# Expert blocks of a decoder: w2 and output bias copied by DMA into a ring of four buffers instead of read in place

**Profile.** One profiled execution on the slowest core, in us unless ns is written; L12 is line 12 of the kernel. 1 busy time (PEld: TensorE's weight loads), 2 busy tenths in 40 slices (PEclk: granted clock), 3 DMA queues, 4 the chain that ended last, 5 costly groups with the idle time before them and its releaser, 6 DMA issues. The chain is left out here.

```text
span 1480.6 us, 42906 instructions
## 1 busy us (share of the span) xinstructions
PE 1178.3 (80%) x12673; PEld 867.2 (59%) x12674; DVE 927.4 (63%) x2737; ACT 665.1 (45%) x1552; POOL 622.7 (42%) x724
## 2 busy tenths in 40 slices
PE   2699999999999999889952895598999424099997
PEld 1466666666666666666642785366666213088886
DVE  6578787877676666666564453577675665255554
ACT  2244444455555566556610442255556101055543
POOL 6323323323232333223127575434231247667776
PEclk9999999999999999999955898799999555599999
DMA  4644453444545555555261332545551153334443
GB/s 113 70 53 50 51 53 46 54 56 56 58 55 57 66 72 77 68 76 67 35 195 50 52 50 53 89 61 66 63 67 25 52 172 100 79 55 54 54 55 37
DMA packets 196518, 98.41 MB, mean 66 GB/s; under 512 B 26578, under 2 KB 192930, under 8 KB 196368
## 3 DMA queue, kind: packets, MB, share of 16 engines
q1 hardware_dynamic: 171408, 83.20, 37.4%
q0 software_dynamic: 19920, 11.36, 5.8%
q10 hardware_dynamic: 5040, 1.98, 0.6%
HBM read 27.84 MB, written 19.98 MB: 32 GB/s over the span
## 5 line engine op out<-in xcount | busy, mean ns | idle before, releaser
L293 DVE TENSOR_REDUCE attn_mx<-attn_ps_s 128x4 f32<-128x512 f32 x512 | 347.1, 685 | 185.8 <-PE attn_ps_s L499 181.6
L423 ACT ACTIVATE attn_pt<-attn_ps_t 128x512 f32<-128x512 f32 x512 | 306.6, 599 | 338.2 <-PE attn_ps_t L517 228.8
L499 PE MATMUL attn_ps_s<-kst,qst 126*128 126x128 bf16 x2048 | 206.6, 225 | 53.4 <-DMA kst<-attn_kp 51.0
L528 PE MATMUL attn_ps_o<-attn_pt,v 128*32 128x128 f32 x4096 | 221.9, 289 | 14.9 <-ACT attn_pt L423 12.8
L499 PEld LDWEIGHTS attn_ps_s<-kst,qst 126*128 126x128 bf16 x2048 | 150.4, 100 | 125.3 <-issue 53.4
L517 PE MATMUL attn_ps_t<-qst,kst 128*128 128x128 bf16 x2048 | 202.5, 222 | 0.0
L1037 ACT ACTIVATE ffn_hid<-ffn_ps_h,ffn_W 128x128 f32<-128x128 f32 x468 | 135.0, 369 | 148.5 <-PE ffn_ps_h L981 145.6
L270 POOL TENSOR_SCALAR attn_vareps<-attn_stat 128x2 f32<-128x2 f32 x48 | 10.6, 222 | 399.2 <-DVE attn_stat L373 399.2
L517 PEld LDWEIGHTS attn_ps_t<-qst,kst 128*128 128x128 bf16 x2048 | 147.6, 99 | 33.4 <-issue 2.1
L918 POOL DMA_INDIRECT out<-ffn_yb,ffn_xb x78 | 127.0, 1629 | 59.0 <-issue 51.5
L989 PE MATMUL ffn_ps_y<-ffn_W,ffn_hid 128*128 x936 | 132.5, 285 | 12.1 <-ACT ffn_hid L1037 4.5
(11 more groups left out here) (185 smaller groups left out, 1933.9 us busy)
## 6 DMA issues: line engine op xcount, KB each, us to landing
qst<-attn_qp SPq DMA_DIRECT2D x384, 64.0 KB
kst<-attn_kp SPq DMA_DIRECT2D x384, 64.0 KB
ffn_xb<-rows SPq DMA_DIRECT2D x117, 65.0 KB, 1.9
ffn_W<-in_F_w SPq DMA_DIRECT2D x2, 2048.0 KB, 10.0
ffn_W<-in_F_w SPq DMA_DIRECT2D x16, 256.0 KB, 5.1
X<-in_x SPq DMA_DIRECT2D x16, 128.0 KB, 3.4
qst<-attn_mpT SPq DMA_DIRECT2D x128, 8.0 KB
attn_xn<-in_ctx SPq DMA_DIRECT2D x16, 128.0 KB, 4.7
```

The costliest lines, as they stand in the source:

```text
L293: dve.tensor_reduce(mx[:, s, HB * c:HB * (c + 1)], ps_s[:, c % 2, :].rearrange("q (h k) -> q h k", h=HB), AX.X, ALU.max).then_inc(s_max, 1)
L423: nc.scalar.activation(pt[:, c, :], ps_t[:, c % 2, :], ACT.Exp).then_inc(p_ready, 1)
L499: op = pe.matmul(ps_s[:, c % 2, j * P:(j + 1) * P], qst[0:ROWS_MAX, slot, h, s * P:(s + 1) * P], kst[0:ROWS_MAX, slot, h, s * P:(s + 1) * ...
L528: op = pe.matmul(ps_o[32 * j:32 * (j + 1), c, :], v1[:, slot, s, HB * c + j, :], pt[:, c, j * P:(j + 1) * P], start=True, stop=True, tile_ ...
```

**Old kernel.**

| what | value |
|---|---|
| median of 3 runs | 1487.01 us (1484.35 to 1491.02) |
| the profiled execution | 1482.47 us, span of its trace 1480.6 us |
| TensorE matmul busy | 1178.3 us (80%) |
| VectorE busy | 927.4 us (63%) |
| ScalarE busy | 665.1 us (45%) |
| GpSimd busy | 622.7 us (42%) |
| output matmuls, L989 | 936 records, 132.5 us, mean 285 ns |
| blocks of layer 1, 1310 to 1470 us: TensorE busy | 151.72 us of 160 |
| the same stretch: granted TensorE clock, DMA share | 1.00, 0.43 (55 GB/s) |

**Reference program.**

```python
# layer 0: one expert per token, capacity 640, relu, weight top_prob
hdn = relu(einsum('ecd,edf->ecf', buf, w1) + b1[:, None, :])      # d = 128, f = 512
eout = einsum('ecf,efd->ecd', hdn, w2) + b2[:, None, :]
...
# layer 1: two experts per token, gelu, weight from a softmax of the two best logits
y = gelu(xf @ W1e + b1e, approximate=False) @ W2e + b2e
acc = acc + ge[:, None] * y
```

**Patch.** A ring `w2` of four buffers (128 x 640 float32, w2 and bias of one expert) is added. For each block SyncE, after it has issued the fetch of the block's rows, waits until the block four earlier has its bias added, reads the expert's number and issues a DMA from `W2` to the ring, both in SBUF. TensorE and VectorE read the ring and no longer read the expert's number for the output. SyncE also waits for the resident weights once before the first block.

```diff
+    RW = 4
...
+        w2 = sb("w2", [P, RW, FF + P])
...
+            sync.wait_ge(e_in, 16 * (NE + 3))
             sync.wait_ge(scattered, 16 * K * NSEQ)
 
             def body(sync, b, t, lap):
...
                 at = sync.value_load(source_i[0:1, bass.ds(b, 1)], min_val=0, max_val=EMPTY)
                 sync.dma_start(xb[:, t, :], rows_dram[bass.ds(at, SLOTS)]).then_inc(xb_in[t], 16)
+                wait(sync, y_biased, b - RW + 1)
+                settle(sync, passed_sync)
+                e = sync.value_load(expert[0:1, bass.ds(b, 1)], min_val=0, max_val=NE - 1)
+                sync.dma_start(w2[:, t % RW, :], W2[:, bass.ds(e, 1), :].rearrange("p e c -> p (e c)")).then_inc(w2_in[t % RW], 16)
...
-            def output(b, t):
-                e = pe.value_load(expert[0:1, bass.ds(b, 1)], min_val=0, max_val=NE - 1)
+            def output(b, t, use):
+                wait(pe, w2_in[t % RW], use, unit=16)
                 wait(pe, h_ready, (b + 1) * FC)
                 wait(pe, y_biased, b - 1)
                 for c in range(FC):
-                    op = pe.matmul(ps_y[:, t % 2, 0:P], hid[:, t % 2, c, :], W2[:, bass.ds(e, 1), c * P:(c + 1) * P].rearrange("p e c -> p (e c)"),
+                    op = pe.matmul(ps_y[:, t % 2, 0:P], hid[:, t % 2, c, :], w2[:, t % RW, c * P:(c + 1) * P],
                                    start=c == 0, stop=c == FC - 1)
...
             def output(b, t):
-                e = dve.value_load(expert[0:1, bass.ds(b, 1)], min_val=0, max_val=NE - 1)
                 wait(dve, y_done, b + 1)
                 y = yb[:, t, :]
-                dve.tensor_tensor(y, ps_y[:, t % 2, 0:P], W2[:, bass.ds(e, 1), FF:].rearrange("p e c -> p (e c)"), ALU.add).then_inc(y_biased, 1)
+                dve.tensor_tensor(y, ps_y[:, t % 2, 0:P], w2[:, t % RW, FF:], ALU.add).then_inc(y_biased, 1)
```

More of the change, by code:

```diff
@@ L803, in ffn_stage @@
         y_out = [sem(f"y_out{k}") for k in range(RB)]
-        btr_done, bT_ready, w1_ready = sem("btr_done"), sem("bT_ready"), sem("w1_ready")
+        btr_done, bT_ready, w1_ready, w2_in = sem("btr_done"), sem("bT_ready"), sem("w1_ready"), [sem(f"w2_in{k}") for k in range(RW)]
         h_done, h_ready, y_done, y_biased, y_ready = (sem(k) for k in ("h_done", "h_ready", "y_done", "y_biased", "y_ready"))
@@ L997, in body @@
                 if b_on(b, 2):
-                    output(b - 2, (t - 2) % RB)
+                    output(b - 2, (t - 2) % RB, lap * (RB // RW) + (t - 2) // RW + 1)
             blocks(pe, body, pe.Fori)
@@ L1002, in _ @@
             for b in (BLOCKS - 2, BLOCKS - 1):
-                output(b, b % RB)
+                output(b, b % RB, b // RW + 1)
         @block.scalar
```

**Outcome.** The kernel now needs 5.8% more time.

| | before | after |
|---|---|---|
| median of four runs each | 1487.32 us | 1576.22 us |
| ratio after / before, 95% interval | | 1.0579 [1.0531, 1.0627] |
| the profiled execution; span of its trace | 1482.47; 1480.6 us | 1568.42; 1566.5 us |
| first transpose to last scaling, layer 0 (39 blocks) | 88.6 us | 116.3 us |
| the same, layer 1 (78 blocks) | 178.0 us | 234.3 us |

The kernel became 5.8% slower. One of the four runs after the change (1596.79 us) was in a slower state of the chip, and the ratio leaves it out. Of the 85.9 us between the two spans, 27.7 + 56.3 = 84.0 us lie in the expert blocks. The times of a layer run from the start of its first transpose on TensorE to the start of its last scaling on VectorE (L1209 before, L1215 after). A distance is that of the scalings of two neighbouring blocks, as the mean over a stretch.

A forecast was written before the change was run, and what follows sets the result against it. SyncE's in-order issuing, with a shortened prefetch, was to hold the period near 2.6 us. 80 x 0.35 + 37 x 0.35, about +41 us, less overlap gave +36 us: 1523 us, range 1472 to 1565.

The forecast's parts named there:

- TensorE gives back at most 0.30 us in each looped block, 24 us in all: 80 looped expert blocks: taking the read and indexed operand off TensorE saves at most about 0.30 us each, 24 us.
- SyncE becomes what sets the pace: Expert blocks: the added read, register work and issue make SyncE, issuing in order, need more time per block than TensorE.
- SyncE needs 2.4 to 2.7 us per looped block, taken as 2.6: Looped blocks: SyncE's row fetch, 1.5 us, plus w2 copy, 0.9 to 1.2 us; period near 2.6 us.
- The 37 blocks written out lose 0.35 us each, 13 us, as SyncE needs 2.1 to 2.4 us there: Blocks ahead of the loop: row fetch 1.20 us plus w2 copy 0.9 to 1.2 us; 37 x 0.35 us lost.
- The prefetch, shortened by the ring of four, also holds the period: Row fetches in expert blocks: prefetch falls from eight blocks to about four, helping hold the period near 2.6 us.
- The sum, +36 us: Whole kernel: 80 x 0.35 + 37 x 0.35 = about +41 us, less some overlap at the ends.
- The way to the other side: Looped blocks: SyncE's read overlaps, copies land in time, TensorE's period drops 0.2 us, 1471 us; over 0.5% faster had chance 0.22.

**Why the prediction missed the size.**

Main cause of the outcome: SyncE's own instructions. For every block it has to issue two transfers with a read of an index each, which takes it 2.80 us inside a lap of the loop and 3.02 us on average over the laps; TensorE, which needed 2.29 us before and could have run at 1.90 us, then waits for its rows. With each copy cut from 640 to 16 columns the kernel took 1567.1 us, against 1576.2 us with the change and 1487.3 us before, so it is not the bytes in the main; with the read of the copy's expert number, its register work and its check taken away and all bytes copied it took 1502.0 us; with no copies per block, 1457.5 us.

The steps of the prediction, each followed by what the runs showed:

- **TensorE gives back at most 0.30 us in each looped block, 24 us in all.** Right in kind and a little small. Without copies the loops ran at 1.90 to 1.96 us, 0.33 to 0.39 us per block less than before, and the kernel 30 us faster.
- **SyncE becomes what sets the pace.** Right. Its waits fell from 53.2 us in 160 us to 0.8 us in 200 us, and the chain that ended last runs through its lines.
- **SyncE needs 2.4 to 2.7 us per looped block, taken as 2.6.** This step failed; the mechanism was right and the term too small. The row fetch was put at 1.5 us, an average over whole laps, and took 1.45 us inside a lap. The w2 copy was put at 0.9 to 1.2 us and took 1.36 us: its issue alone is 0.505 us, against 0.346 us for the row fetch, the read with register work, check and the gaps between them is another 0.73 us, and its wait with gaps the remaining 0.12 us. To this come 3.02 - 2.80 = 0.22 us per block from the first half of each lap of eight blocks. There SyncE spends about 0.8 us more at the first block, where the loop turns, and 0.3 to 0.4 us more at each of the next three, with two register instructions more and longer reads. The looped blocks so lost 3.02 - 2.29 = 0.73 us each, not 0.35, which is 58 us instead of 28. The loss is a small difference of two large times, so 14% too little for SyncE made it less than half.
- **The 37 blocks written out lose 0.35 us each, 13 us, as SyncE needs 2.1 to 2.4 us there.** Too small as well. SyncE's row fetches in the first eight blocks of layer 1 stood 2.78 us apart on average. The prediction took the row fetch's share from the 1.20 us between two transposes; SyncE's own fetches stood 1.29 us apart there before the change. The first eight blocks went from 2.11 to 2.69 us each. With 84.0 us in the expert blocks, some 26 us are left for the written-out blocks and the start of each layer.
- **The prefetch, shortened by the ring of four, also holds the period.** Not seen: SyncE waited 0.8 us of 200 for a ring buffer, and the rows landed 1.9 us after their issue. The ring begins to hold SyncE only once its own work is cut: with the read taken away it waited 5.5 us of 100 for a buffer.
- **The sum, +36 us.** Measured +89 us: the loss was rightly named and came out 2.5 times as large.
- **The way to the other side, where SyncE's read is cheap and the kernel takes 1471 us.** The read is 0.27 us by its own row, but with what belongs to it, it takes 0.73 us, and taking it away gave back 74 us.

Page and case: the Trainium skill's "Perfetto Trace Analysis", in "What 'DMA-bound' means", names as one kind of bound the issuing sequencer, to be known by a track that is solid DMA slices. Here the sequencer is the bound while its two DMA slices fill 0.346 + 0.505 = 0.85 us of 2.80 us; the rest are reads, register work, semaphores and the gaps between them.

**What to carry to other kernels.**

Moving a dynamic read from a compute engine to the issuing engine was paid in full here, as that engine issues in order and was close to the block's period. In such a case add up its instructions, read, register work, checks, waits, issue and the turn of the loop, from the views by line, and compare the sum with the period, before counting bytes. Its time per block without waits, taken from the start of a stage where no buffer has to come free, was a lower bound: 2.6 us in most of those blocks, against 2.80 us inside a lap and 3.02 us on average over the laps. To tell issue from traffic, keep the instructions and shrink the bytes, then keep the bytes and drop an instruction.

**What the runs showed of the hardware.**

The issue of a 128-row copy inside SBUF took 0.50 us with 64 bytes per row as with 2560 bytes, and 0.47 us with a fixed source; a row fetch from DRAM, 128 x 520 bytes, took 0.35 us.

A read of one index by SyncE took 0.27 us in the median. With the change the first read of a lap follows the issue of a copy and the turn of the loop or its entry: in the ten laps it took 0.53 to 0.77 us with the change and 0.54 to 0.81 us with the fixed expert, both with copies of 320 KB, but 0.27 to 0.39 us with copies of 8 KB and 0.28 to 0.34 us before. So the turn alone does not lengthen it; the large copy with it does, by a way that no run shows. The Trainium skill's "DMA: Bandwidth & Descriptors", in "Latency and other measured facts", gives about 600 ns as the floor of such a load. By that floor the two reads of a block would take 1.2 us, an estimate from the page's figure; the medians here, 0.276 and 0.271 us, make less than half of it, and the measurement decides.

VectorE's copy of w1 (128 x 512) rose from 428 to 494 ns in the mean with the change, while its median stayed at 428 ns. The mean was 498 ns with the narrow copies and 436 ns with the fixed expert and the full ones, so the bytes copied are not the reason. The longer ones go with GpSimd's scatter: with the change 47 of the 117 copies took more than 450 ns, and 43 of these started 0.50 to 0.82 us after a scatter had started, where none of the 70 shorter ones did. Before the change no copy started there and one took more than 450 ns. Why a copy is held just there was not tried. About 5 us more lie between the end of layer 0's blocks and the first blocks of layer 1; their cause was not tried either.
